# End of a layer rebuilt with read-outs from PSUM and ranks by quarters, and four drives of unit 0 made earlier

## The chip, the core and the metric

The kernel runs on one core of one Trainium2 chip. The metric is device time of one launch in microseconds (us), on that core. TensorE, VectorE, ScalarE and GpSimd each execute their own instruction stream in order; SyncE only starts DMAs here. The streams meet at semaphores.

## The reference, cut to what matters

One layer of a language model over 4 rows of 512 positions with 64 channels:

```python
h = tok(x, positions)                 # (4, 512, 64)
h = h + attn(layernorm(h))            # forward scan, norm, backward scan, plus a gated convolution
h = h + ffn(layernorm(h))
```

`tok` sums, over 512 bytes and 4 scales, `exp(-z*z/2) * cos(phase + 2*pi*z)` times an amplitude: per tile of 128 bytes an envelope, a wave, their product, and a matrix product into a field. `attn` is a selective state-space scan, `state = state * decay + drive` with `decay = exp(dt * A)` and `drive = dt * x * B`, read out by `y = sum_n state * C`, gated and projected; first forward, then on the flipped, normalised result. `ffn` ranks all 512 positions of a row by a router weight, keeps those of the top half and adds `weight * (gelu(x w1 + b1) w2 + b2)` for them.

## The kernel before, in words

Field. 16 tiles (4 per row). For each, VectorE prepares phases (`prepare`), ScalarE makes envelopes and sines, VectorE multiplies them (`multiply`, L1020), and TensorE sums four products into the field (L786). `DVE_ORDER` is a list written by hand: after the last `prepare`, VectorE makes products 11 to 15 and nothing else. ScalarE copies a row's finished field out of PSUM (`field_out`, L1133); its last one stands in ScalarE's order behind the sixth decay.

Scans. A unit is one row in one direction: 0 to 3 forward, 4 to 7 backward. A unit has 16 scan steps; step c = 16 * unit + 4 * m + g covers 128 lanes by 512 positions. For a step ScalarE makes the decay in PSUM (L1269), VectorE the drive (L990, `B` broadcast by TensorE into PSUM, times `dx_rep` in SBUF) and the scan (L1010), GpSimd the read-out (L1386, state times `c_rep`, both in SBUF), TensorE the sum over n (L774). The 32-row pieces of `dt` and `dt * x` are spread over 128 partitions by DMA from SyncE's queue (`spread_dt` L524, `spread_dtx` L541), those of `C` too (L552). VectorE makes drives two steps ahead of the scan (`LEAD_DX`), so unit 0 begins with three drives and then its first scan.

Small steps. Norms, projections and the feed-forward of other rows are put between the scan steps by `make_plan`: a table of (unit, slot) with names, worked through by every engine in its own order. Products of these steps share two PSUM banks in turn (`FILL`): a product waits until the one two before it has been read out.

End. The last read-out (step 127) is VectorE's (`last_readout`, L997), the three before it GpSimd's. Then, for the last row (v = 7): gate (L932), centering and projection (`ln3_center`), square and copy (L1215, L1216), variance, reciprocal root, `ln3_out`, router product, router copy (L1226), a load of ScalarE's gelu table (L1246), the router weights turned into columns (`ffn_col`, L707; `ffn_col_copy`, L1229), rank bits by quarters on VectorE (L957 to L960), the first half of the feed-forward (`ffn_up_a`, `ffn_up_b`; gelus L1250), the sum of the rank bits (L714, L715), mask (L948), the second half (`ffn_down`), output (L968, L974) and its DMA. The feed-forward of v = 5 and v = 6 lies among the last scan steps and among these.

Of the kernel before, what the change touches and what calls it, by code (L numbers as in the profile page):

```python
# [35 lines left out]
ST = SEQ // 128  # L36
# [30 lines left out]

LEAD_DECAY, LEAD_B, LEAD_DX = 2, 5, 2
# [30 lines left out]
def make_plan():  # L99
# [5 lines left out]
    def steps(v, u, s, *which):  # L105
        for k, n in which:
# [73 lines left out]
DVE_DRIVES = [c for c in range(UNITS * P_DIM) if not on_pool(c)]  # L180
# [12 lines left out]
def run(kind, *tiles):  # L193
# [21 lines left out]
    + run("multiply", 11, 12, 13, 14, 15))  # L215
# [3 lines left out]
SPREAD_AT = (11, 13)  # L219


def early(slots):
# [9 lines left out]
                "ffn_up": ["up0", "up1"], "ffn_up_a": ["up0"], "ffn_up_b": ["up1"], "ffn_down": ["y"]}  # L232
# [28 lines left out]
def build(nc, ids, w64, w128, pos, const, out):  # L261
    with ExitStack() as ctx:
# [129 lines left out]
        def evacuated(eng, product, v):  # L392
# [8 lines left out]
                 "lnsq lasthc rankbits ranksigns ranksq ties ahead out last_out bias diag skip yread outwc").split()  # L401
# [9 lines left out]
        s_pool_drive = sem("s_pool_drive")  # L411
        s_state = sem("s_state")
# [87 lines left out]
        def _(sp_):  # L500
# [25 lines left out]
            def spread_dtx(k):  # L526
                v, g = divmod(k, G)
                sp_.wait_ge(S["dtx"], v + 1)
                if k < RQ:
                    sp_.wait_ge(s_field, TILES if k == RQ - 1 else 10)  # L530
                    if k == RQ - 3:
                        sp_.wait_ge(s_decay, G)
                        sp_.wait_ge(s_drive, G)
# [42 lines left out]
        def _(pe):  # L576
# [71 lines left out]
            def small(name, v):  # L648
# [41 lines left out]
                elif name == "ln3_center":  # L690


                    pe.wait_ge(S["h1c"], b + 1)
                    pe.wait_ge(S["yread"], v + 1)
                    fill("m3", v, D, [(centering, h1_all[:, b, :]), (out_wc[:, 1, :], gated[:, 0, :])])
# [13 lines left out]
                elif name == "ffn_rank_sum" and v >= UNITS - 2:  # L709
                    pe.wait_ge(S["rankbits"], ST * (v - UNITS + 3))  # L710
                    k = FILL["rank", v]
                    pe.wait_ge(s_evac[k % 2], k // 2)
                    for t in range(ST):
# [3 lines left out]
                    last.then_inc(s_fill[k % 2], 1)  # L717
# [29 lines left out]
            def spread_B(k):  # L747

                v, m = divmod(k, M)
                if m == 0:  # L750
                    evacuated(pe, "B", v)
                if k >= 2:
                    pe.wait_ge(s_drive, drives_until(G * (k - 1) - 1))
                mm(b_rep[k % 2][:, :], sel[:, m, :], Bt[:, v % 2, :], start=True, stop=True).then_inc(s_brep, 1)  # L754

            def sum_n(c):
# [13 lines left out]
                if g % 2 == 0:  # L770
                    pe.wait_ge(s_hc, min(c + 2, UNITS * P_DIM - 1))
                    if c == UNITS * P_DIM - 2:
                        pe.wait_ge(S["lasthc"], 1)
# [39 lines left out]
        def _(ve):  # L813
# [161 lines left out]

            def drive_step(c):
                v, p = divmod(c, P_DIM)
                m, g = order(p)
                if on_pool(c):
                    return  # L980
                k, n = G * v + g, drives_until(c) - 1
                if c == 0:
                    ve.wait_ge(s_wave, TILES)
# [8 lines left out]
            def last_readout():  # L992

                c = UNITS * P_DIM - 1
                ve.wait_ge(s_crep[(M * UNITS - 1) % RW], 16 * PL * ((M * UNITS - 1) // RW + 1))
                ve.wait_ge(s_state, c + 1)
                v_.tensor_tensor(hc[c % RH], state[c % RS], c_rep[(M * UNITS - 1) % RW], ALU.mult).then_inc(S["lasthc"], 1)  # L997

            def scan_step(c):
                v, g = c // P_DIM, c % G  # L1000
                ve.wait_ge(s_decay, c + 1)
                if on_pool(c):
# [43 lines left out]
            jobs = {"prepare": prepare, "multiply": multiply, "constants": lambda _: later_constants(),  # L1046
# [4 lines left out]
            for u, s in CORE_SLOTS:  # L1051
                for name, v in PLAN.get((u, s), []):
                    small(name, v)
                if 0 <= u < UNITS:
# [7 lines left out]
                    if c == UNITS * P_DIM - 1:  # L1062
                        last_readout()
# [257 lines left out]
        def _(po):  # L1321
# [11 lines left out]
            def small(name, v):  # L1333
# [4 lines left out]
                elif name == "dtx_out":  # L1338
                    evacuated(po, "dt", v)
                    if v >= 2:  # L1340
                        po.wait_ge(s_drive, drives_until(P_DIM * (v - 2) + G - 1))
# [14 lines left out]
                elif name[:-1] == "pool_drive":  # L1356
# [4 lines left out]
                    if v >= 2:  # L1361
# [29 lines left out]
            for u, s in CORE_SLOTS:  # L1391
                for name, v in PLAN.get((u, s), []):
                    small(name, v)
                if 0 <= u < UNITS and (u, s) != (UNITS - 1, P_DIM - 1):
# [85 lines left out]
```

## Time and profile before

| | us |
|---|---|
| median of 3 runs | 383.42 (383.42 to 383.49) |
| the profiled execution | 385.84 |
| its span, first to last instruction | 383.8 |
| VectorE busy | 343.1 (89%) |
| TensorE busy | 319.3 (83%) |
| ScalarE busy | 313.5 (82%) |
| GpSimd busy | 234.9 (61%) |

Rows of a timeline give start, duration, engine (PE TensorE, DVE VectorE, ACT ScalarE, POOL GpSimd, SPq the DMA queue of SyncE), line of the kernel, operation, what is written from what, the shape, the count, and in brackets the idle time before it and what ended it. All times are from the start of the span. Buffers that share memory go by the first name, so a state can stand as `turn` or `env`.

### The profile page before, as it was taken

The page shows a single profiled execution, that of the slowest core. Times are in us where ns is not written, and L with a number is a line of the kernel's source. Part 1 is how long each engine was busy: PE and PEld are TensorE (multiplying, and loading weights), DVE is VectorE, ACT ScalarE, POOL GpSimd, SP SyncE. Part 2 cuts the span into 40 slices and gives each one's busy share as a digit, 9 for nine tenths or more (in the row PEclk, how much of TensorE's full clock was granted, in tenths as well). Part 3 has the DMA queues.
Part 4 walks back from the last instruction along what each step waited for, and adds up shares of the span by engine and source line. Part 5 has one row for each costly group of instructions (what it writes and reads, how often), then busy time and mean ns, then how long its engine had stood idle before and what let it go on. Part 6 is the DMA issues. An engine that isn't in the chain of part 4 may idle for free. (4 is left out here: it accounts for less than half of the span.)

```text
span 383.8 us, 3914 instructions
## 1 busy us (share of the span) xinstructions
PE 319.3 (83%) x969; PEld 91.1 (24%) x970; DVE 343.1 (89%) x454; ACT 313.5 (82%) x422; POOL 234.9 (61%) x194
## 2 busy tenths in 40 slices
PE   1969549697999999899899899759896888888665
PEld 1423213222322222222212222112221223213121
DVE  4899999999948999999999999969999887998752
ACT  5799996989999495996987979988967889695540
POOL 4100000004510488799999999998899999899220
PEclk9998859979999999999999999969999999999996
DMA  7500000000064347283293372661471661100000
GB/s 254 152 1 0 0 1 0 0 2 0 1 146 100 75 89 186 63 191 84 61 210 85 73 212 52 133 165 38 103 178 39 137 154 39 43 1 0 14 15 14
DMA packets 16790, 29.83 MB, mean 78 GB/s; under 512 B 3264, under 2 KB 3264, under 8 KB 16768
## 3 DMA queue, kind: packets, MB, share of 16 engines
q1 hardware_dynamic: 16768, 29.58, 31.7%
q8 instruction: 8, 0.13, 0.1%
q14 instruction: 14, 0.11, 0.1%
HBM read 3.88 MB, written 0.52 MB: 11 GB/s over the span
## 5 line engine op out<-in xcount | busy, mean ns | idle before, releaser
L1010 DVE TENSOR_TENSOR_SCAN turn<-bank,turn 128x512 f32<-128x512 f32 x128 | 153.9, 1216 | 9.3 <-ACT bank L1269 9.1
L1269 ACT ACTIVATE bank<-xd,neg_A 128x512 f32<-128x512 f32 x112 | 74.5, 682 | 16.0 <-DVE turn L1010 15.4
L1386 POOL TENSOR_TENSOR env<-turn,env 128x512 f32<-128x512 f32 x63 | 78.8, 1270 | 6.9 <-DVE turn L1010 4.3
L786 PE MATMUL bank<-env,amps 128*64 128x512 f32 x128 | 61.3, 632 | 5.1 <-DVE amps L917 4.9
L1337 POOL TENSOR_TENSOR xn<-hot,first_split 64x512 f32<-64x512 f32 x4 | 8.0, 2003 | 81.7 <-ACT first_split L1157 81.7
L990 DVE TENSOR_TENSOR turn<-bank,amps 128x512 f32<-128x512 f32 x83 | 55.6, 672 | 0.1
L1386 POOL TENSOR_TENSOR turn<-turn,amps 128x512 f32<-128x512 f32 x32 | 40.3, 1269 | 21.8 <-DVE turn L1010 19.7
L1121 ACT ACTIVATE env<-xd,neg_half 128x512 f32<-128x512 f32 x64 | 40.8, 711 | 3.5 <-PE bank L786 3.4
L1020 DVE TENSOR_TENSOR env<-env,turn 128x2048 f32<-128x2048 f32 x16 | 36.2, 2289 | 7.1 <-ACT turn L1129 7.1
L1386 POOL TENSOR_TENSOR turn<-turn,env 128x512 f32<-128x512 f32 x32 | 40.0, 1268 | 0.3 <-issue 0.3
L774 PE MATMUL bank<-env,const_sb 128*32 128x512 f32 x128 | 34.8, 622 | 5.0 <-POOL env L1386 4.1
L774 PE MATMUL bank<-turn,const_sb 128*32 128x512 f32 x128 | 32.7, 601 | 4.1 <-POOL turn L1386 4.1
L754 PE MATMUL bank<-hid,const_sb 128*128 128x512 f32 x64 | 36.0, 645 | 0.0
L645 PE MATMUL bank<-env,w_sb 128*128 128x512 f32 (+1 forms) x50 | 25.7, 619 | 6.2 <-ACT turn L1177 6.2
L1031 DVE TENSOR_SCALAR turn<-pos_sb,turn_at,turn_w 128x512 int32<-128x512 f32 x64 | 30.6, 545 | 0.0
L1129 ACT ACTIVATE turn<-turn 128x2048 f32<-128x2048 int32 x16 | 29.4, 1900 | 0.1
L786 PEld LDWEIGHTS bank<-env,amps 128*64 128x64 f32 x128 | 18.2, 146 | 47.0 <-issue 41.4
L645 PE MATMUL bank<-xn,w_sb 128*128 128x512 f32 x40 | 20.9, 623 | 7.8 <-POOL xn L1337 2.8
L1040 DVE TENSOR_SCALAR turn<-turn 128x2048 int32<-128x2048 int32 x16 | 19.6, 1228 | 0.2
L1363 POOL TENSOR_TENSOR turn<-env,amps 128x512 f32<-128x512 f32 x13 | 16.5, 1268 | 0.0
L990 DVE TENSOR_TENSOR turn<-bank,first_rest 128x512 f32<-128x512 f32 x24 | 16.2, 673 | 0.0
L754 PEld LDWEIGHTS bank<-hid,const_sb 128*128 128x128 f32 x64 | 9.5, 188 | 26.9 <-issue 15.8
(198 smaller groups left out, 488.8 us busy)
## 6 DMA issues: line engine op xcount, KB each, us to landing
env<-hid SPq DMA_DIRECT2D x96, 64.0 KB, 2.0
xd<-turn SPq DMA_DIRECT2D x24, 256.0 KB, 4.6
amps<-turn SPq DMA_DIRECT2D x24, 256.0 KB, 4.5
amps<-hid SPq DMA_DIRECT2D x32, 64.0 KB, 2.6
first_rest<-turn SPq DMA_DIRECT2D x8, 256.0 KB, 4.6
xd<-first_rest SPq DMA_DIRECT2D x4, 256.0 KB, 4.6
amps<-first_rest SPq DMA_DIRECT2D x4, 256.0 KB, 5.1
ids_sb<-ids SPq DMA_DIRECT2D x1, 768.0 KB, 6.3
```

Of the source, the lines that this page charges most:

```text
L645: last = mm(shared[k % 2][0:rows, 0:rhs.shape[-1]], lhsT, rhs, start=i == 0, stop=i == len(pairs) - 1)
L754: mm(b_rep[k % 2][:, :], sel[:, m, :], Bt[:, v % 2, :], start=True, stop=True).then_inc(s_brep, 1)
L774: mm(y_ps[32 * g:32 * g + 32, :], ssum, hc[c % RH], start=False, stop=m == M - 1, tile_position=(0, 32 * g)).then_inc(s_ysum, 1)
L786: last = mm(field_ps[b % 2][0:D, :], amps[:, j, s, :], env[:, j % RE, s, :], start=t == 0 and s == 0, stop=t == ST - 1 and s == SCALES - 1)
L990: v_.tensor_tensor(drive[n % RC], b_rep[(M * v + m) % 2][:, :], dx_rep[k % RQ], ALU.mult).then_inc(s_drive, 1)
L1010: v_.tensor_tensor_scan(state[c % RS], decay[c % RD][:, :], driven, 0.0, ALU.mult, ALU.add).then_inc(s_state, 1)
L1020: v_.tensor_tensor(env[:, j % RE, :, :], env[:, j % RE, :, :], turn[:, j % RT, :, :], ALU.mult).then_inc(s_wave, 1)
L1031: last = v_.tensor_scalar(fixed[:, s, :], pos_sb[:, j // ST, :], turn_at[:, j, s:s + 1], turn_w[:, j, s:s + 1], ALU.subtract, ALU.mult)
L1121: last = act(env[:, j % RE, s, :], xd2[:, j % RX, :], ACT.Exp, scale=neg_half[:, j, s:s + 1])
L1129: act(turn[:, j % RT, :, :], turn[:, j % RT, :, :].bitcast(I32), ACT.Sin, scale=TWO_PI / 2.0 ** 32).then_inc(s_sin, 1)
L1269: act(decay[c % RD][:, :], dt_rep[k % RP], ACT.Exp, scale=neg_A[:, v // BATCH, p:p + 1]).then_inc(s_decay, 1)
L1386: tt(hc[c % RH], state[c % RS], c_rep[k % RW], ALU.mult).then_inc(s_hc, 1)
```

## The change

Five edits.

1. Four drives of unit 0 are made by VectorE between products 11 and 12, into a buffer of their own (`pool_drive`, free by then); the scan of step 0 now waits for product 15. For this `dt * x` is spread before `dt` in unit 0, and TensorE broadcasts the first `B` after tile 9 and not after tile 11.
2. Steps 125 to 127 are read out by VectorE, with `C` broadcast by TensorE into PSUM (`spread_last_C`, put in slot 12 of unit 7).
3. `ln3_center` starts its first product ahead of the wait for the gate.
4. The gelu table of the last row is loaded behind the copy of the columns.
5. The rank sum of v = 7 takes the quarters as their bits come: three, then the first half of `ffn_down`, then the fourth, then the mask, then the second half. That of v = 6 waits by quarters too.

```diff
-                  (7, "ffn_table"), (8, "ffn_col"), (8, "ffn_col_copy"), (8, "ffn_gelu_a"),
+                  (8, "ffn_col"), (8, "ffn_col_copy"), (8, "ffn_table"), (8, "ffn_gelu_a"),
                   *((9, f"ffn_rank{t}") for t in range(ST)), (9, "ffn_up_b"), (9, "ffn_gelu_b"),
-                  (11, "ffn_rank_sum"), (11, "ffn_mask"), (12, "ffn_down"), (12, "ffn_out"))
+                  (11, "ffn_rank_a"), (11, "ffn_down_a"), (11, "ffn_rank_b"), (11, "ffn_mask"), (12, "ffn_down_b"), (12, "ffn_out"))
...
-    + run("multiply", 11, 12, 13, 14, 15))
+    + run("multiply", 11) + run("ahead_drive", *range(AHEAD))
+    + run("multiply", 12, 13, 14, 15))
...
-SPREAD_AT = (11, 13)
+SPREAD_AT = (9, 13)
...
-                ahead_of_dtx = RD2 if v == 0 else G
-                for g in range(ahead_of_dtx):
-                    spread_dt(k + g)
+                if v:
+                    for g in range(G):
+                        spread_dt(k + g)
                 for g in range(G):
                     spread_dtx(k + g)
-                for g in range(ahead_of_dtx, G):
-                    spread_dt(k + g)
+                if v == 0:
+                    for g in range(G):
+                        spread_dt(k + g)
...
+                    k = FILL["m3", v]
+                    pe.wait_ge(s_evac[k % 2], k // 2)
+                    mm(shared[k % 2][0:D, :], centering, h1_all[:, b, :], start=True, stop=False)
                     pe.wait_ge(S["yread"], v + 1)
-                    fill("m3", v, D, [(centering, h1_all[:, b, :]), (out_wc[:, 1, :], gated[:, 0, :])])
+                    mm(shared[k % 2][0:D, :], out_wc[:, 1, :], gated[:, 0, :], start=False, stop=True).then_inc(s_fill[k % 2], 1)
...
+                elif name == "ffn_down_a":
+                    evacuated(pe, "up0", v)
+                    k = FILL["y", v]
+                    pe.wait_ge(s_evac[k % 2], k // 2)
+                    mm(shared[k % 2][0:D, :], w128c("ffn_w2")[:, 0:D], ffh(v)[0], start=True, stop=False, skip_group_check=True)
...
+                    for t in {"a": range(ST - 1), "b": range(ST - 1, ST), "m": range(ST)}[name[-1]]:
+                        pe.wait_ge(S["rankbits"], ST * (v - UNITS + 2) + t + 1)
...
+            def spread_last_C():
+                evacuated(pe, "C", UNITS - 1)
+                k = M * UNITS - 2
+                pe.wait_ge(s_drive, drives_until(G * (k + 1) - 1))
+                mm(b_rep[k % 2][:, :], sel[:, M - 1, :], Ct[:, (UNITS - 1) % 2, :], start=True, stop=True).then_inc(S["lastcrep"], 1)
...
+                if (u, s) == (UNITS - 1, P_DIM - 4):
+                    spread_last_C()
                 for name, v in PLAN.get((u, s), []):
                     small(name, v)
...
+            def ahead_drive(g):
+                ve.wait_ge(s_wave, TILES - ST)
+                ve.wait_ge(s_brep, 1)
+                ve.wait_ge(s_dxrep[g], 16)
+                v_.tensor_tensor(pool_drive[:, g, :], b_rep[0][:, :], dx_rep[g], ALU.mult).then_inc(s_ahead_drive, 1)
...
-                v_.tensor_tensor(hc[c % RH], state[c % RS], c_rep[(M * UNITS - 1) % RW], ALU.mult).then_inc(S["lasthc"], 1)
+                ve.wait_ge(S["lastcrep"], 1)
+                ve.wait_ge(s_state, UNITS * P_DIM)
+                for c in range(UNITS * P_DIM - LAST_READ, UNITS * P_DIM):
+                    ve.wait_ge(s_ysum, c - RH + 1)
+                    v_.tensor_tensor(hc[c % RH], b_rep[(M * UNITS - 2) % 2][:, :], state[c % RS], ALU.mult).then_inc(S["lasthc"], 1)
```

`AHEAD` is 4 and `LAST_READ` 3. The rest of the diff moves waits to the new semaphores (`s_ahead_drive`, `lastcrep`) and counts.

## Rows read from the trace of the kernel before

**Rows 1.** Chain of waits that ended last: start, duration, what.
```profile
354.77 3.42 DVE env L997
369.29 1.28 ACT L1246
376.29 3.32 PE bank L645 x4
```

**Rows 2.** GpSimd's timeline, end.
```profile
355.14 2.48 POOL L1386 TENSOR_TENSOR env<-turn,env 128x512 f32<-128x512 f32 x2
```

**Rows 3.** VectorE's timeline, from the last field products into unit 0.
```profile
116.98 8.90 DVE L1020 TENSOR_TENSOR env<-env,turn 128x2048 f32<-128x2048 f32 x4 [7.11 <-ACT turn L1129]
125.92 1.89 DVE L990 TENSOR_TENSOR turn<-bank,amps 128x512 f32<-128x512 f32 x3
...
143.41 1.22 DVE L1010 TENSOR_TENSOR_SCAN turn<-bank,turn 128x512 f32<-128x512 f32 x1 [0.20 <-ACT bank L1269]
```

**Rows 4.** ScalarE's timeline: the last field copy.
```profile
134.58 0.59 ACT L1133 ACTIVATE h<-bank 64x512 f32<-64x512 f32 x1 [1.49 <-PE bank L786]
```

**Rows 5.** Busy time of stretches: length, PE, PEld, DVE, ACT, POOL, granted clock, DMA share, GB/s.
```profile
134.58:143.38 8.80, 8.36 (x28) 2.26 (x28) 8.64 (x11) 8.62 (x13) 7.04 (x6) 1.00 0.41 78
372.00:373.00 1.00, 0.51 (x2) 0.00 (x0) 1.00 (x5) 0.45 (x1) 0.00 (x0) 0.77 0.06 16
378.00:380.00 2.00, 1.60 (x2) 0.02 (x1) 0.36 (x1) 0.00 (x0) 0.00 (x0) 0.66 0.00 0
```

**Rows 6.** TensorE's timeline around field tiles 11 to 15.
```profile
118.10 1.13 PE L754 MATMUL bank<-hid,const_sb 128*128 128x512 f32 x2
119.42 7.05 PE L786 MATMUL bank<-env,amps 128*64 128x512 f32 x16 [0.20 <-DVE env L1020]
```

**Rows 7.** SyncE's timeline: issues of the four first spreads of dt * x.
```profile
108.05 5.39 SPq L541 DMA_DIRECT2D amps<-first_rest  x4
```

**Rows 8.** The last of these four: count, KB, us from issue to landing.
```profile
amps<-first_rest SPq DMA_DIRECT2D x1, 256.0 KB, 5.0
```

**Rows 9.** VectorE's timeline, end.
```profile
348.25 0.68 DVE L948 SCALAR_TENSOR_TENSOR env<-bank,pos_sb 64x512 f32<-64x512 f32 x1 [1.30 <-PE bank L732]
...
349.99 0.73 DVE L968 SCALAR_TENSOR_TENSOR env<-bank,w_sb,env 64x512 f32<-64x512 f32 x1
...
359.49 0.69 DVE L932 TENSOR_TENSOR env<-bank,env 128x512 f32<-128x512 f32 x1 [1.31 <-PE bank L774]
...
363.15 0.74 DVE L936 SCALAR_TENSOR_TENSOR h<-bank,w_sb,h 64x512 f32<-64x512 f32 x1
...
370.79 0.29 DVE L957 TENSOR_SCALAR turn<-turn,wcols 128x128 bf16<-128x128 f32 x1 [2.52 <-ACT wcols L1229]
```

**Rows 10.** TensorE's timeline, end.
```profile
348.05 1.88 PE L645 MATMUL bank<-pos_sb,w_sb 128*64 128x512 f32 x4
...
360.28 1.04 PE L645 MATMUL bank<-h,const_sb 128*64 128x512 f32 x2 [0.91 <-issue]
361.16 1.02 PE L645 MATMUL bank<-env,out_wc 128*64 128x512 f32 x2
...
364.50 0.38 PE L714 MATMUL bank<-turn,weights 128*64 128x512 bf16 x1
...
365.59 1.90 PE L645 MATMUL bank<-pos_sb,w_sb 128*64 128x512 f32 x4
...
369.41 0.38 PE L707 MATMUL bank<-const_sb,turn 1*128 1x1 f32 x4
371.38 1.13 PE L645 MATMUL bank<-xn,w_sb 128*128 128x512 f32 x2 [1.59 <-ACT turn L1250]
373.95 0.63 PE L714 MATMUL bank<-turn,weights 128*64 128x512 bf16 x1 [1.45 <-DVE turn L960]
```

**Rows 11.** ScalarE's timeline, end.
```profile
370.65 0.68 ACT L1250 ACTIVATE turn<-bank,w_sb 128x512 f32<-128x512 f32 x1
```

More of the change, by code:

```diff
@@ L66 @@
 RH = 8
+LAST_READ = 3
 LEAD_DECAY, LEAD_B, LEAD_DX = 2, 5, 2
@@ L177, in on_pool @@
     return v >= 1 and m == M - 1 and g < POOLED
-DVE_DRIVES = [c for c in range(UNITS * P_DIM) if not on_pool(c)]
+AHEAD = G
+DVE_DRIVES = [c for c in range(AHEAD, UNITS * P_DIM) if not on_pool(c)]
 def drives_until(c):
@@ L231 @@
                 "conv": ["cv"], "ffn_route": ["w"], "ffn_col": ["wc"], "ffn_rank_sum": ["rank"],
-                "ffn_up": ["up0", "up1"], "ffn_up_a": ["up0"], "ffn_up_b": ["up1"], "ffn_down": ["y"]}
+                "ffn_up": ["up0", "up1"], "ffn_up_a": ["up0"], "ffn_up_b": ["up1"], "ffn_down": ["y"],
+                "ffn_rank_a": ["rank"], "ffn_down_a": ["y"]}
 def number_fills():
@@ L400, in build @@
         names = ("rstd1 xn dtx rstd2 sc2 y1n cgelu h1c rstd3 xn3 hx "
-                 "lnsq lasthc rankbits ranksigns ranksq ties ahead out last_out bias diag skip yread outwc").split()
+                 "lnsq lasthc lastcrep rankbits ranksigns ranksq ties ahead out last_out bias diag skip yread outwc").split()
         S = {n: sem("s_" + n) for n in names}
@@ L411, in build @@
         s_pool_drive = sem("s_pool_drive")
+        s_ahead_drive = sem("s_ahead_drive")
         s_state = sem("s_state")
@@ L708, in small @@
                     last.then_inc(s_fill[k % 2], 1)
-                elif name == "ffn_rank_sum" and v >= UNITS - 2:
-                    pe.wait_ge(S["rankbits"], ST * (v - UNITS + 3))
+                elif name == "ffn_down_a":
[3 more added lines that the diff above has]
+                    mm(shared[k % 2][0:D, :], w128c("ffn_w2")[:, 0:D], ffh(v)[0], start=True, stop=False, skip_group_check=True)
+                elif name == "ffn_down_b":
+                    evacuated(pe, "up1", v)
+                    k = FILL["y", v]
+                    mm(shared[k % 2][0:D, :], w128c("ffn_w2")[:, D:2 * D], ffh(v)[1], start=False, stop=True,
+                       skip_group_check=True).then_inc(s_fill[k % 2], 1)
+                elif name in ("ffn_rank_a", "ffn_rank_b") or name == "ffn_rank_sum" and v == UNITS - 2:
                     k = FILL["rank", v]
-                    pe.wait_ge(s_evac[k % 2], k // 2)
-                    for t in range(ST):
+                    if name != "ffn_rank_b":
+                        pe.wait_ge(s_evac[k % 2], k // 2)
+                    for t in {"a": range(ST - 1), "b": range(ST - 1, ST), "m": range(ST)}[name[-1]]:
+                        pe.wait_ge(S["rankbits"], ST * (v - UNITS + 2) + t + 1)
                         mm(shared[k % 2][0:D, :], ones_bf, bits[t], start=t == 0, stop=False, skip_group_check=True)
@@ L716, in small @@
                                   stop=t == ST - 1, skip_group_check=True)
-                    last.then_inc(s_fill[k % 2], 1)
+                    if name != "ffn_rank_a":
+                        last.then_inc(s_fill[k % 2], 1)
                 elif name == "ffn_rank_sum":
@@ L1062, in _ @@
                     if c == UNITS * P_DIM - 1:
[L1063 removed]
+                        last_readouts()
         @block.scalar
@@ L1340, in small @@
                     if v >= 2:
-                        po.wait_ge(s_drive, drives_until(P_DIM * (v - 2) + G - 1))
+                        if v == 2:
+                            po.wait_ge(s_ahead_drive, AHEAD)
+                        else:
+                            po.wait_ge(s_drive, drives_until(P_DIM * (v - 2) + G - 1))
                     tt(dtx_of(v), dt_of(v), x_in(v), ALU.mult).then_inc(S["dtx"], 1)
@@ L1360, in small @@
                     po.wait_ge(s_dxrep[k % RQ], 16 * (k // RQ + 1))
-                    if v >= 2:
+                    if v == 1:
+                        po.wait_ge(s_state, AHEAD)
+                    else:
                         po.wait_ge(s_state, P_DIM * (v - 1) + (M - 1) * G + g + 1)
@@ L1393, in _ @@
                     small(name, v)
-                if 0 <= u < UNITS and (u, s) != (UNITS - 1, P_DIM - 1):
+                if 0 <= u < UNITS and u * P_DIM + s < UNITS * P_DIM - LAST_READ:
                     read_out(u * P_DIM + s)
```

32 lines of the change are left out of this document (18 added, 14 removed).

## The prediction

> **What bounds the kernel now.** I read the chain of waits first, then each engine's timeline at the two places that the diff touches, and last the granted clock there.
>
> The end is one serial chain. VectorE's single read-out takes 3.42 us [rows 1], and GpSimd's last two read-outs lie beside it until 357.62 [rows 2]. Then come the gate, the norm, the router, ScalarE's table load (1.28 us, on the chain [rows 1]), rank bits, rank sum and `ffn_down` (to 379.61 [rows 1]), with one engine at work and the others waiting. What is saved there counts in full.
>
> At the front VectorE sits idle for 7.11 us until product 12, because ScalarE's sines are late [rows 3]. Then it makes four products, three drives (1.89 us) and the first scan. This looks like time to be had. But scan 9 begins at 143.41 after an idle time of 0.20 that a decay on ScalarE ended [rows 3]. ScalarE gets there from its last field copy, at 134.58, which waited for TensorE's tile 15 [rows 4]. From there to 143.38 it is busy 8.62 of 8.80 us [rows 5]. So at scan 9 the bound is TensorE's field and then ScalarE, not VectorE.
>
> **The change part by part.** All times are of the profiled execution (385.84 us, span 383.8). The median of the runs shown is 383.42; I take the saving in us over from the one to the other.
>
> *Four drives made early.* They leave the path between product 15 and scan 0: three at 0.63 (1.89/3), and a fourth between the scans, so scan 0 can start some 1.8 us sooner. TensorE, though, starts tile 12 after product 12, idle 0.20 before it, and works through tiles 12 to 15 with the spread of the second B between them [rows 6]; none of that starts earlier. The field copy stays at 134.58, and behind it stand decays 6 onward, the table loads for the softplus of unit 1 and decays 8 and 9. VectorE reaches scan 9 earlier and waits. What passes is at most the 0.20 that it waited already, and ScalarE's own 0.18 of slack in that stretch. I take 0; above it stands 1.8 if ScalarE turns out not to hold it.
>
> The wait that is added: drive 3 waits for the fourth spread of dt * x, and behind it stand products 12 to 15, for which TensorE waits. Before, the four issues went out from 108.05 in 5.39 us, 1.35 each, so the last at about 112.1, and it landed 5.0 later, at 117.1 [rows 7, 8]. Two spreads of dt went ahead of them and now follow. The first issue can't go much sooner, since it waits for tile 9 of the field. Two fewer in the queue are worth up to 2 x 1.35, so the last lands between 114.4 and 117.1. I take the middle, 115.8: drive 3 ends at 116.4, before product 12 at 116.98, and costs nothing. At the late end it ends at 117.7, and all is 0.75 late. The spreads of dt, moved behind, are due for the decays of the first scans, after product 15 (116.98 + 8.90 = 125.88 [rows 3]). Four more issues of 1.35 behind 113.4 end at 118.8, and with 5.0 to land the last is there at 123.8. The spread of the first B moves from 118.10 to after tile 9, which delays tiles 10 and 11 by its 1.13; TensorE took that 1.13 just before the wait for product 12 [rows 6], so the sum up to there is the same.
>
> *Read-outs from PSUM.* Gone: 3.42 us of VectorE. Added: three products at, I say, 0.63 each, 1.89. That is the price of a drive, which has the same operands (PSUM times SBUF into SBUF, 128x512) [rows 3]. The upper bound is the one read-out that the trace has, 3.42 each. That row's operands are both in SBUF, and it ended 0.57 after GpSimd's last read-out [rows 1, 2], so it looks held up by GpSimd, which has nothing left to do there now. I keep 3.42 for a rival.
>
> Also added: TensorE broadcasts C in slot 12, after the rank sum of v = 5 and ahead of `ffn_down` of v = 5, 1.13 us long [rows 6]. This one is on the path. VectorE had waited 1.30 for that rank sum, and its L968 began at 349.99, as `ffn_down` ended (348.05 + 1.88) [rows 9, 10]. So L968, the last drive and scans 125 to 127 move back by 1.13 less the overlap of chained products, say 1.1. The read-outs then begin at 355.87 and end at 357.76, against 354.77 + 3.42 = 358.19. Saving: 0.43, not 1.5.
>
> *Centering ahead of the gate.* Before: gate 359.49 + 0.69 = 360.18, the first product of `ln3_center` at 360.28, the second at 361.16 [rows 9, 10]. After: the first runs while the gate runs, and the second follows the gate by the same 0.10. Saving: 0.88. Together 1.31. Next in line is a bank: the rank sum of v = 6 goes into the one that VectorE's L936 empties. L936 starts 3.66 after the gate (363.15 - 359.49), behind the rank bits of v = 6, and takes 0.74 [rows 9]. The gate now starts at 359.06, so L936 ends at 363.46, and the rank sum starts at 363.5, where it was at 364.50 [rows 10]. Of 1.31, 1.0 is left from here on to the router and its copy.
>
> *Table load moved.* The copy of the columns waited for the load until 370.57 [rows 1], while the columns were there at 369.41 + 0.38 = 369.79 [rows 10]. It can go 0.73 earlier. The rank bits, begun at 370.79 [rows 9], begin 1.73 earlier with the 1.0 and are done at about 372.17, not 373.90. The load now stands ahead of the first gelu. Copy 368.85 to 369.02, load to 370.30, gelu 0.68 [rows 11] to 370.98. `ffn_up_b` waits for that gelu's bank and, with 1.13 [rows 10], ends at 372.16. So what was hidden is now level with the bits: the rank sum can start at 372.15.
>
> *Quarters.* TensorE's orders are, from there, three quarters, half of `ffn_down`, the fourth quarter, the other half. Before they were four quarters, then both halves, from 373.95 to 379.61 without a gap [rows 1, 10]. Splitting saves little by itself, because the bits are all there when TensorE arrives. The same work starts at 372.15 in place of 373.95: 1.80 saved in all. The mask is hidden behind the second half. `ffn_down_a` wants the second gelu read out of its bank (372.9), and the three quarters end about then.
>
> *The clock.* The granted clock fell from 2.4 to 1.2 GHz within 372 to 373 (mean 0.77 of full) and came back within 378 to 380 (0.66) [rows 5]. TensorE had been idle for 1.59 us before `ffn_up_b` and 1.45 after it [rows 10]. At 1.2 GHz the rank sum and `ffn_down` took 379.61 - 373.95 = 5.66; the same pair for v = 6 at 2.4 GHz took 365.59 + 1.90 - 364.50 = 2.99 [rows 10]. So the low level costs 2.67 there. After the change TensorE has a longer gap ahead of `ffn_up_b` (columns to 368.79, next 371.03: 2.24) and no gap behind it. I expect the fall at the same time, 372.5. Then some 0.4 us of the sum's work is done at the high level that was done at the low one, worth another 0.4. The clock's return may come in the last half, for up to 0.8 more; I don't count it.
>
> A rule that speaks against the change stands in the Trainium skill, "TensorE: Matmul & The Clock Gate", section "What's actually happening": the throttled clock is the default, and only activity releases it. By that the longer gap would bring the low clock before `ffn_up_b`; the rival below has its price. The trace agrees that the clock fell around gaps of 1.59 and 1.45; it doesn't show a gap of 2.24 at this place.
>
> Sum: 1.80 + 0.4 = 2.2 us; 383.42 - 2.2 = 381.2.
>
> **The rivals.**
> - *The front pays too.* The 1.8 us of drives come through, if ScalarE's stretch after the field copy shrinks. For it: VectorE is the busiest engine. Against: the copy waits for TensorE, and ScalarE is full after it [rows 4, 5]. 383.42 - 4.0 = 379.4.
> - *The clock stays up.* TensorE's work from `ffn_up_b` on has no gap now. Then 2.67 more is saved than 1.80, so 4.5: 378.9. Against: the longer gap ahead.
> - *The clock falls before `ffn_up_b`.* At the ratio 5.66/2.99 that product takes 2.1 in place of 1.13, the sum starts at 373.2, all of it at 1.2 GHz: 0.75 saved, 382.7.
> - *The fourth spread of dt * x lands late.* At 117.1, product 12 is 0.75 late, and so are tile 12, tile 15 and the field copy. 2.2 - 0.75 = 1.45: 382.0.
> - *Slower: read-outs from PSUM cost what the old one cost.* If 3.42 is the price of a read-out there and not of GpSimd's company, three take 10.26, 8.4 more than in my sum: 383.42 - 2.2 + 8.4 = 389.6. It decides for slower from 1.36 us each ((2.2 + 1.89)/3). Against: 0.63 for a drive with the same kinds of operands.
>
> **How the numbers follow.** My forecast 0.50 (own range 380.4 to 381.7); front pays 0.10; clock stays up 0.12; clock falls early 0.11; spread late 0.12; slow read-outs 0.05. The range 379.2 to 382.7 leaves out most of the second rival on one side and the last on the other. A measurement of this kernel can tell about 0.2%, 0.77 us, from no change. The early fall of the clock lies on that bound, and I count it as the same for the most part: faster 0.85, within 0.2% 0.10, slower 0.05.
>
> **What would show it.** Front: scan 0 at about 126.0, product 12 still at about 117, the field copy still at 134.6, more idle time of VectorE before scans 6 to 9, and scan 9 within 0.3 of 143.4. If scan 9 comes at 141.6, I am wrong there. End: L968 of v = 5 later by about 1.1; three read-outs of 0.63 in a row, the gate near 359.1; the second centering product 0.1 after the gate; bits from about 369.1; the table load between column copy and gelu; `ffn_up_b` near 371; no gap in TensorE's work from then on; and the stretch from 372 on tells by its granted clock which of the three clock cases it is. The prediction fails if the read-outs are far from 0.63, or if TensorE's order puts a new wait between the quarters and the halves.

## The result, and the profile after

The changed kernel takes 379.62 us (median of 4 runs: 379.20, 379.48, 379.77, 386.60), the one before 383.46 in the same set (383.42 to 383.49, 4 runs); the ratio is 0.9869, 95% interval 0.9822 to 0.9916. The run at 386.60 had the lowest mean clock (0.945) and is left out of that ratio. The forecast was 381.2, a gain of 2.2; found was 3.8 by the medians and 5.0 by the ratio (3.2 to 6.8 by its interval). The profiled execution took 379.20 us with a span of 377.3, against 385.84 and 383.8.

VectorE's timeline of the changed kernel, front and end (start, duration, engine, line, operation, what is written from what; brackets: idle before, and what ended it):

```profile
110.88 0.69 DVE L1014 TENSOR_TENSOR turn<-bank,amps 128x512 f32<-128x512 f32 x1 [0.82 <-DMA amps<-first_rest]
...
114.92 0.69 DVE L1014 TENSOR_TENSOR turn<-bank,amps 128x512 f32<-128x512 f32 x1 [1.05 <-DMA amps<-first_rest]
115.52 8.89 DVE L1064 TENSOR_TENSOR env<-env,turn 128x2048 f32<-128x2048 f32 x4
124.46 2.34 DVE L1054 TENSOR_TENSOR_SCAN turn<-bank,turn 128x512 f32<-128x512 f32 x2
...
139.50 1.22 DVE L1054 TENSOR_TENSOR_SCAN turn<-bank,turn 128x512 f32<-128x512 f32 x1 [1.22 <-ACT bank L1313]
...
141.79 1.22 DVE L1054 TENSOR_TENSOR_SCAN turn<-bank,turn 128x512 f32<-128x512 f32 x1 [0.48 <-ACT bank L1313]
...
346.04 0.68 DVE L982 SCALAR_TENSOR_TENSOR env<-bank,pos_sb 64x512 f32<-64x512 f32 x1 [1.30 <-PE bank L754]
...
348.96 0.74 DVE L1002 SCALAR_TENSOR_TENSOR env<-bank,w_sb,env 64x512 f32<-64x512 f32 x1 [1.10 <-PE bank L652]
...
353.75 1.89 DVE L1036 TENSOR_TENSOR env<-bank,turn 128x512 f32<-128x512 f32 x3
356.95 0.69 DVE L966 TENSOR_TENSOR env<-bank,env 128x512 f32<-128x512 f32 x1 [1.31 <-PE bank L806]
...
366.90 0.88 DVE L991 TENSOR_SCALAR turn<-turn,wcols 128x128 bf16<-128x128 f32 x1 [1.76 <-ACT wcols L1273]
...
373.91 0.68 DVE L1008 TENSOR_TENSOR env<-env,h 64x512 f32<-64x512 f32 x1
```

At the front the drives stand in the old idle time and scan 0 follows the four products; but before scans 8 and 9 (139.50 and 141.79) VectorE now waits 1.22 and 0.48 for a decay of ScalarE, where scan 9 waited 0.20 [rows 3]. The drives' time has become idle time. At the end three read-outs take 0.63 each, where one took 3.42 [rows 1], and L1002 (L968 before) waits 1.10 for the `ffn_down` that C's broadcast pushed back.

TensorE's timeline, end:

```profile
345.94 1.13 PE L785 MATMUL bank<-hid,const_sb 128*128 128x512 f32 x2
...
356.76 1.07 PE L703 MATMUL bank<-h,const_sb 128*64 128x512 f32 x2
357.70 1.07 PE L705 MATMUL bank<-env,out_wc 128*64 128x512 f32 x2
...
361.37 0.40 PE L735 MATMUL bank<-turn,weights 128*64 128x512 bf16 x1
...
366.29 0.38 PE L717 MATMUL bank<-const_sb,turn 1*128 1x1 f32 x4
368.92 1.13 PE L652 MATMUL bank<-xn,w_sb 128*128 128x512 f32 x2 [2.26 <-ACT turn L1294]
369.98 0.40 PE L735 MATMUL bank<-turn,weights 128*64 128x512 bf16 x1
...
370.92 1.04 PE L723 MATMUL bank<-turn,w_sb 128*64 128x512 f32 x2
371.80 0.38 PE L735 MATMUL bank<-turn,weights 128*64 128x512 bf16 x1
...
372.07 1.02 PE L727 MATMUL bank<-turn,w_sb 128*64 128x512 f32 x2
```

The centering (356.76) runs beside the gate and its second product starts 0.75 after the gate starts, where it was 1.67 [rows 9, 10]. From `ffn_up_b` (368.92) on TensorE has no gap, and a quarter takes 0.38 to 0.40, where it took 0.63 [rows 10].

ScalarE's timeline, end; and the windows of the end (columns as in [rows 5]):

```profile
366.70 0.17 ACT L1273 ACTIVATE wcols<-bank 128x4 f32<-128x4 f32 x1 [0.56 <-PE bank L717]
366.89 1.28 ACT L1290 ACT_TABLE_LOAD   x1
368.19 0.69 ACT L1294 ACTIVATE turn<-bank,w_sb 128x512 f32<-128x512 f32 x1
```
```profile
370.00:372.00 2.00, 2.00 (x10) 0.86 (x10) 0.61 (x2) 0.69 (x1) 0.00 (x0) 1.00 0.00 0
372.00:374.00 2.00, 1.10 (x4) 0.20 (x2) 1.51 (x3) 0.00 (x0) 0.00 (x0) 1.00 0.00 0
```

The table load stands behind the column copy, and the granted clock is 1.00, the 2.4 GHz level, where it fell before (0.77 over 372 to 373 [rows 5]).

In GpSimd's timeline this add now lies beside the first rank bit, which took 0.88 and had taken 0.29 [rows 9]:

```profile
366.44 1.26 POOL L1418 TENSOR_TENSOR h<-h,xn 64x512 f32<-64x512 f32 x1
```

Differences of start times, stage by stage, of the profile before, of the one after, and of a second profile of the changed kernel (the run a1_whole below, 380.88 us):

| stage | before | after | gained | again | forecast |
|---|---|---|---|---|---|
| start to product 12 | 116.98 | 115.52 | 1.46 | -0.25 | 0 |
| product 12 to scan 9 | 26.43 | 26.27 | 0.16 | 0.15 | 0 to 0.20 |
| scan 9 to the mask of v = 5 | 204.84 | 204.25 | 0.59 | 0.61 | 0 |
| mask of v = 5 to the gate | 11.24 | 10.91 | 0.33 | 0.34 | 0.43 |
| gate to rank sum of v = 6 | 5.01 | 4.42 | 0.59 | 0.59 | 0.57 |
| that to the column copy | 6.07 | 5.33 | 0.74 | 0.74 | 0.73 |
| column copy to rank sum of v = 7 | 3.38 | 3.28 | 0.10 | 0.09 | 0.07 |
| rank sum to the last sum (before L974) | 6.46 | 3.93 | 2.53 | 2.53 | 0.4 |

The four end stages ahead of the last give 1.76 where 1.80 was forecast. The last gives 2.53: 5.66 at 1.2 GHz [rows 1, 10] became 3.1 at 2.4 GHz.

The first and third rows are no work of the change. The first is the field at another granted clock (over 40 to 60 it was 0.66 in the trace of before, 0.74 in that after and 0.66 again in a1), and it turns round in the second profile. Over the 17 profiles of this text product 12 starts anywhere from 115.45 (f2) to 119.36 (g4), and in the three of the changed kernel alone (after, a1, g3) from 115.52 to 117.35.

The third is the stretch from 250 to 264, whose granted clock was 0.76 in the trace of before and 0.88 in that after; it was 0.88, too, in the profiles of f1, f2 and f3 below, which have no part of the change. In all 17 the row is 204.77 to 204.84 where that clock was 0.76 and 204.20 to 204.27 where it was 0.88. So up to 4.5 us of a run's time (3.9 and 0.6) hang on stages whose work no edit here changes, and a run's mean clock holds theirs as well as the end's: a1 has 0.964 and g1 below has 0.958, both with a high clock at the end. The windows of that stretch, before, then after, then f1:

```profile
250.00:264.00 14.00, 10.35 (x22) 2.05 (x24) 10.94 (x12) 11.29 (x18) 13.71 (x12) 0.76 0.47 117
```
```profile
250.00:264.00 14.00, 11.97 (x32) 2.62 (x32) 12.10 (x14) 11.57 (x19) 13.47 (x12) 0.88 0.39 102
```
```profile
250.00:264.00 14.00, 11.48 (x30) 2.59 (x32) 11.61 (x13) 11.58 (x18) 13.49 (x11) 0.88 0.40 106
```

### The profile page after: what moved, and what is told of

It is laid out like the page before. It is cut to its first block and busy times, and to the rows that moved or that the text cites. A ratio compares the mean times of both kernels' runs of the same rounds, so it can differ in the third digit from the quotient of the medians.

```text
span 377.3 us, 3921 instructions
## 1 busy us (share of the span) xinstructions
PE 313.7 (83%) x972; PEld 89.8 (24%) x972; DVE 342.3 (91%) x456; ACT 313.4 (83%) x422; POOL 226.4 (60%) x192
## 5 line engine op out<-in xcount | busy, mean ns | idle before, releaser
L1435 POOL TENSOR_TENSOR env<-turn,env 128x512 f32<-128x512 f32 x61 | 76.2, 1270 | 7.4 <-DVE turn L1054 4.7
L818 PE MATMUL bank<-env,amps 128*64 128x512 f32 x128 | 58.4, 607 | 5.1 <-DVE amps L951 4.9
L1381 POOL TENSOR_TENSOR xn<-hot,first_split 64x512 f32<-64x512 f32 x4 | 5.5, 1362 | 82.4 <-ACT first_split L1201 82.4
L1028 DVE TENSOR_TENSOR turn<-bank,amps 128x512 f32<-128x512 f32 x79 | 52.5, 664 | 0.5 <-PE bank L779 0.5
L1075 DVE TENSOR_SCALAR turn<-pos_sb,turn_at,turn_w 128x512 int32<-128x512 f32 x64 | 32.5, 570 | 0.0
L818 PEld LDWEIGHTS bank<-env,amps 128*64 128x64 f32 x128 | 17.3, 140 | 44.3 <-issue 39.0
```

What stands on the lines that cost most here:

```text
L818: last = mm(field_ps[b % 2][0:D, :], amps[:, j, s, :], env[:, j % RE, s, :], start=t == 0 and s == 0, stop=t == ST - 1 and s == SCALES - 1)
L1028: v_.tensor_tensor(drive[n % RC], b_rep[(M * v + m) % 2][:, :], dx_rep[k % RQ], ALU.mult).then_inc(s_drive, 1)
L1075: last = v_.tensor_scalar(fixed[:, s, :], pos_sb[:, j // ST, :], turn_at[:, j, s:s + 1], turn_w[:, j, s:s + 1], ALU.subtract, ALU.mult)
L1435: tt(hc[c % RH], state[c % RS], c_rep[k % RW], ALU.mult).then_inc(s_hc, 1)
```

## The experiments

Each kernel ran in turn with the kernel before on the same chip; the ratio and its interval are against that. Medians of before differ between these sets (384.44, 385.09, 386.04 and 386.08 us, each over 11 to 35 runs, from 382.42 to 387.57), and so does its mean granted clock per run (0.973 in the shortest, 0.948 to 0.949 in the longest). So kernels are compared by their ratios, and steps by differences inside one profile.

**The front alone.** e1_front_only is before with edit 1, e2_end_only the changed kernel without it:

```diff
-    + run("multiply", 11, 12, 13, 14, 15))
+    + run("multiply", 11) + run("ahead_drive", *range(AHEAD))
+    + run("multiply", 12, 13, 14, 15))
```

> The kernel before with edit 1 alone (four drives between products 11 and 12, dt * x spread ahead of dt, first B after tile 9). Theory (TensorE's tile 15 and then ScalarE hold unit 0): scan 0 starts with product 15's end, but scan 9 starts 26.2 to 26.5 us after product 12 does, as before (143.41 - 116.98 = 26.43), and the time is within 0.5 us of the kernel before. Rival (the drives were on the path): scan 9 24.6 after product 12, the time 1.8 less.

> The whole change without edit 1. Theory: as fast as the whole change (379.5) within 0.5 us, because all of the saving lies behind the last scans. Rival (front pays too): 1.8 us slower than the whole change, 381.3.

e1: 384.47, ratio 0.9997 (0.9967 to 1.0027). e2: 382.04, ratio 0.9926 (0.989 to 0.9961). VectorE's timeline of e1:

```profile
134.36 0.69 DVE L1002 TENSOR_TENSOR turn<-bank,amps 128x512 f32<-128x512 f32 x1 [0.51 <-PE bank L762]
139.69 1.22 DVE L1027 TENSOR_TENSOR_SCAN turn<-bank,turn 128x512 f32<-128x512 f32 x1 [1.22 <-ACT bank L1286]
141.99 1.22 DVE L1027 TENSOR_TENSOR_SCAN turn<-bank,turn 128x512 f32<-128x512 f32 x1 [0.48 <-ACT bank L1286]
```

The idle times are those of the changed kernel, and from product 12 (115.72) to scan 9 it is 26.27; in e2, with the old front, 26.43 (115.64 to 142.07). The front is worth 0.16, and TensorE's field and ScalarE hold the rest; the interval of e1 leaves no room for the rival's 1.8. e2 was expected within 0.5 of the whole and was not: by the ratios it is 1.4 to 2.2 us worse than the three sets of the whole (0.9869, and a1 and g3 below), with intervals that overlap. No profile shows why. In e1, whose end is that of before, the clock fell again, as TensorE's timeline shows (0.63 a quarter):

```profile
372.49 0.63 PE L719 MATMUL bank<-turn,weights 128*64 128x512 bf16 x1 [1.44 <-DVE turn L968]
...
374.62 3.46 PE L650 MATMUL bank<-turn,w_sb 128*64 128x512 f32 x4
```

In e2, whose end is new, it stayed high.

**The clock alone.** f1_before_filled is before with two products that nobody reads, one in each gap around `ffn_up_b`; a2_whole_filled is the changed kernel with two such products in its gap of 2.26; a1_whole is the changed kernel again.

```diff
+                    if v == UNITS - 1:          # behind the columns (a2: twice)
+                        mm(bank[0][0:D, :], centering, h1_all[:, 0, :], start=True, stop=True)
...
+                    if i == 1:                  # f1 only: behind ffn_up_b
+                        mm(bank[0][0:D, :], centering, h1_all[:, 0, :], start=True, stop=True)
```

> The kernel before with two products that nothing reads (64x512, f32), one behind the columns of v = 7 and one behind ffn_up_b, in TensorE's gaps of 1.59 and 1.45 us. Theory (the gaps let the clock fall there): the clock stays at 2.4 GHz to the end, rank sum and ffn_down take 3.0 and not 5.66, and the end is 2.7 us shorter. Rival (where the clock falls doesn't hang on these gaps): 5.66 as before, the time unchanged.

> The whole change once more, for its spread beside the kernel before. Theory (the clock's fall in the last stretch is a matter of chance in both kernels, and the gap ahead of ffn_up_b lets it in): the executions fall into groups some 2.5 us apart, about 379.5 and 382, and the median of many is 1.5 to 3 below the kernel before. Rival (without gaps behind ffn_up_b the clock stays up for good): nearly all executions at 379 to 380, 4.5 to 5 below the kernel before.

> The whole change with two products that nothing reads (64x512, f32, 0.9 us each) between the columns of v = 7 and ffn_up_b, in TensorE's gap of 2.26 us. Theory (the gap lets the clock fall): the group near 382 is gone, the median is 379 to 380. Rival (the slower executions come from elsewhere): the same groups as without the products.

f1: 382.03, ratio 0.9929 (0.9897 to 0.9961), 2.7 us less for work that is of no use. TensorE's timeline of f1:

```profile
369.69 1.13 PE L645 MATMUL bank<-xn,w_sb 128*128 128x512 f32 x2 [0.59 <-ACT turn L1254]
370.74 1.07 PE L744 MATMUL bank<-h,const_sb 128*64 128x512 f32 x2
372.26 0.40 PE L716 MATMUL bank<-turn,weights 128*64 128x512 bf16 x1 [0.44 <-DVE turn L964]
...
373.37 1.88 PE L645 MATMUL bank<-turn,w_sb 128*64 128x512 f32 x4
```

Rank sum and `ffn_down` take 2.99 (372.26 to 375.25) where they took 5.66. a1: 380.95, ratio 0.9885 (0.9844 to 0.9925); a2: 381.25, ratio 0.9898 (0.9862 to 0.9935). In the changed kernel filling the gap buys nothing that can be measured. a1 fits neither of its forecasts: its gain is 4.4 and not 1.5 to 3, and its runs lie between 379.8 and 381.8, two of the six under 380. Its profiled run, 380.88, kept the high clock to the end, so a run of 381 is no sign of a fall there; and a2, with the gap filled, still has runs of 382.06 and 383.46. What sets these runs apart comes, at least in part, from elsewhere.

**Which gap.** f2_first_gap keeps only the first of f1's two products, f3_second_gap only the second.

> The kernel before, with one product that nobody reads (64x512, 0.9 us) added in TensorE's gap between the columns and ffn_up_b, and nothing in the gap behind ffn_up_b. With one product in each gap the median was 2.7 us below before and the last products kept the high clock. Theory A (the gap ahead of ffn_up_b is the one that lets the clock go): ffn_up_b 1.13 us, rank sum and ffn_down about 3.0 us at the high level, median about 2.5 below before. Theory B (the gap behind ffn_up_b is needed for the fall, which is what the change closes): the clock still falls around 372 in the profile, rank sum and ffn_down take about 5.6 us, median within 0.6 of before.

> The kernel before, with one product that nobody reads (64x512, 0.9 us) added in TensorE's gap behind ffn_up_b, and nothing in the gap ahead of it (1.6 us). It closes the gap that the change closes by its earlier bits and its quarters, and leaves the other. Theory B (the gap behind ffn_up_b decides): rank sum and ffn_down take about 3.0 us, median about 2.5 below before. Theory A (the gap ahead of it decides): the clock falls as before, rank sum and ffn_down take about 5.6 us, median within 0.6 of before. If both this and the kernel with the first gap filled lie about 2.5 below, either gap alone is survived and only the two together let the clock go.

f2: 385.79, ratio 0.9986 (0.9954 to 1.0018). f3: 383.75, ratio 0.9953 (0.9928 to 0.9977), 1.8 us less. The medians lean to the gap behind `ffn_up_b`, but the two intervals overlap. Half of f2's 12 runs had a mean clock under 0.96, as 45% of the 89 of before had (f3: 2 of 12); as a1 and g1 show, that is no count of falls at the end. An estimate: the slowest half of f2 lies 5.2 to 6.2 above its fastest run, more than the 4.5 that field and middle gave in any profile, so there the end was probably at the low clock; f3's range is 3.8. The profiles don't bear this out, for in both the clock stayed high; f2's one was its shortest run (span 379.1, mean clock 0.976). TensorE's timeline of f2, with the gap of 1.44 open and quarters at 0.40, then of f3, with the gap of 1.60 open:

```profile
371.84 0.40 PE L716 MATMUL bank<-turn,weights 128*64 128x512 bf16 x1 [1.44 <-DVE turn L962]
...
372.95 1.88 PE L645 MATMUL bank<-turn,w_sb 128*64 128x512 f32 x4
```
```profile
369.68 1.13 PE L645 MATMUL bank<-xn,w_sb 128*128 128x512 f32 x2 [1.60 <-ACT turn L1252]
...
372.25 0.40 PE L714 MATMUL bank<-turn,weights 128*64 128x512 bf16 x1 [0.44 <-DVE turn L962]
```

So with either gap open the clock can stay up, and which of the two matters more isn't shown. The 17 profiles taken together lean the other way from the medians. The clock fell at the end in five of them (before, e1, e4, e5, g4), and each of these has a gap of 1.59 to 2.27 ahead of `ffn_up_b` (in before and e1 the fall came only behind that product, which still took 1.13). Six others with such a gap kept it (f3, after, a1, g3, e2, e3), and so did all six in which that gap is 0.84 or less (f1, f2, a2, g1, g2, b1).

**The quarters.** e3_whole_ranks is the changed kernel without edit 5. g4_whole_ranks_filled_behind adds to e3 a half product that nobody reads in the gap behind `ffn_up_b`, g2_whole_ranks_filled two products in the gap ahead of it; g3_whole_again is the changed kernel beside them.

```diff
-                  (11, "ffn_rank_a"), (11, "ffn_down_a"), (11, "ffn_rank_b"), (11, "ffn_mask"), (12, "ffn_down_b"), (12, "ffn_out"))
+                  (11, "ffn_rank_sum"), (11, "ffn_mask"), (12, "ffn_down"), (12, "ffn_out"))
```

> The whole change, but with the rank sum of v = 7 in one piece behind all four quarters and both halves of ffn_down behind it, as before. Theory (the quarters save nothing by themselves): the work from the first rank product to the end of ffn_down still begins about 370 to 370.6 and takes 3.0 at 2.4 GHz; total within 0.6 us of the whole change. Rival (the quarters are what fills TensorE and keeps its clock up): the clock falls in the last stretch, the work takes 5.7, the time is 2.5 more.

> The changed kernel once more, to be compared with the next two on the same chip. Its ratio to before was 0.9869 and 0.9885 so far; expected again 4 to 5 us below before, and in the profile no gap of TensorE behind ffn_up_b and the clock high from there to the end.

> The changed kernel without the quarters (edit 5), with one half product that nobody reads (64x256, about 0.5 us) in the gap of 0.61 us between ffn_up_b and the rank sum; the gap of 2.26 ahead of ffn_up_b stays. Theory (the quarters pay because they close the gap behind ffn_up_b): the median comes within 1 us of the whole, 0.6 above it by structure. Rival (what the quarters save beside the 0.56 isn't that gap): it stays some 2.5 above the whole, as without the product.

> The changed kernel without the quarters (edit 5), with two products that nobody reads (64x512 each) in the gap of 2.26 us ahead of ffn_up_b; the gap of 0.61 behind it stays. Theory (the gap behind decides): some 2 us or more above the whole, as without the products. Rival (the long gap ahead lets the clock go in the runs that aren't profiled, and filling it is enough): 0.6 above the whole.

e3: 383.42, ratio 0.9965 (0.9932 to 0.9997). g3: 381.71, 0.9891 (0.9847 to 0.9934). g4: 382.18, 0.9893 (0.9842 to 0.9945). g2: 380.57, 0.9891 (0.9838 to 0.9943). TensorE's timeline of e3:

```profile
371.74 1.13 PE L651 MATMUL bank<-xn,w_sb 128*128 128x512 f32 x2 [2.26 <-ACT turn L1281]
373.47 0.40 PE L723 MATMUL bank<-turn,weights 128*64 128x512 bf16 x1 [0.61 <-DVE turn L981]
...
374.58 1.88 PE L651 MATMUL bank<-turn,w_sb 128*64 128x512 f32 x4
```

At the same high clock e3 starts its rank sum 3.96 after the column copy (369.51), the changed kernel 3.28, and it ends `ffn_down` 0.56 later. By the ratios it loses more than that to the whole, 2.8 to 3.7 us, with intervals that hardly meet; and with either gap filled the ratio is that of the whole again. So it looks as if what the quarters save beside 0.56 were the clock. This is argued and not shown: e3's one profile kept the high clock, and the whole never ran in e3's set, where e2, whose end is that of the whole, is only 1.5 us better than e3 (0.9926, intervals overlap). That it must be the gap behind `ffn_up_b` was my theory, and g2 is against it: filling the one ahead served as well.

**C's broadcast and the read-outs.** e4_c_later broadcasts C one slot later; e5_reads_from_sbuf has no broadcast, and its three read-outs take `c_rep` from SBUF as before; g1_c_later_filled is e4 with the two products of a2.

```diff
-                if (u, s) == (UNITS - 1, P_DIM - 4):
+                if (u, s) == (UNITS - 1, P_DIM - 3):
```

> The whole change with the broadcast of C one slot later (slot 13, behind ffn_down of v = 5). Theory (its 1.05 holds VectorE there): L968 of v = 5 follows the scan without the idle time of 1.10, the gate comes 1.0 to 1.1 sooner after that row's mask, the end likewise. Rival (TensorE is the bound there anyway, through the router and ffn_up of v = 6): the sums of the last steps wait for ffn_up, the gate is within 0.3 of where it was.

> The whole change, but VectorE's three read-outs take C from SBUF (c_rep) as the old one did, and the broadcast of C by TensorE is gone. Theory (the 3.42 of the old read-out was GpSimd's work beside it): the three take about 0.7 each, at most one of them longer while GpSimd's add of v = 5 ends; with no broadcast L968 of v = 5 doesn't wait, so the gate is about 0.9 sooner than in the whole change. Rival (a read-out from SBUF costs 3.4 on VectorE by itself): 10.3 for the three, 8 us slower.

> The changed kernel with C's broadcast one slot later (13 in place of 12), and with two products that nobody reads in TensorE's gap ahead of ffn_up_b. Without the products this move brought the gate 1.03 us sooner in its profile, and the clock was low from ffn_up_b to the fourth quarter. Theory: the move is worth 1.0 us and the low clock ate it; filled, ffn_up_b takes 1.13, the last product ends about 1.0 sooner than in the changed kernel, counted from the mask of v = 5, and the median is about 379.9 where the changed kernel's was 380.95 (4.0 to 5.5 below before). Rival: the slot itself costs something later, and filled it stays within 0.5 of 381.8.

e4: 381.85, ratio 0.9921 (0.9884 to 0.9958). e5: 382.15, 0.9917 (0.9885 to 0.995). g1: 382.02, 0.9886 (0.985 to 0.9922). VectorE's timeline of e4, where L1002 no longer waits and the gate comes 9.87 after the mask, not 10.91:

```profile
347.86 0.68 DVE L982 SCALAR_TENSOR_TENSOR env<-bank,pos_sb 64x512 f32<-64x512 f32 x1 [1.30 <-PE bank L754]
...
349.59 0.72 DVE L1002 SCALAR_TENSOR_TENSOR env<-bank,w_sb,env 64x512 f32<-64x512 f32 x1
...
357.73 0.69 DVE L966 TENSOR_TENSOR env<-bank,env 128x512 f32<-128x512 f32 x1 [1.48 <-PE bank L806]
```

And that of e5, three read-outs with both operands in SBUF, with the shortest, middle and longest of the three in ns behind it:

```profile
353.17 2.16 DVE L1034 TENSOR_TENSOR env<-turn,env 128x512 f32<-128x512 f32 x3
```
```profile
L1034 DVE TENSOR_TENSOR env<-turn,env x3: 679/680/955, 353.2 to 354.6; 128x512 f32<-128x512 f32 x3
```

So 3.42 was GpSimd's company: without it the same operation takes 0.68, and 0.96 where it began 0.40 before GpSimd's last add ended (353.57). The broadcast's place costs 1.0, and both kernels get 0.9 to 1.0 back by the gate (e5: 9.98 after the mask). They didn't come out ahead, and in the profile of each the clock was low when `ffn_up_b` began, behind the gap. TensorE's timeline of e4, then of e5:

```profile
369.71 2.07 PE L652 MATMUL bank<-xn,w_sb 128*128 128x512 f32 x2 [2.26 <-ACT turn L1294]
371.71 0.64 PE L735 MATMUL bank<-turn,weights 128*64 128x512 bf16 x1
```
```profile
368.62 2.08 PE L652 MATMUL bank<-xn,w_sb 128*128 128x512 f32 x2 [2.26 <-ACT turn L1292]
```

This is the rival "the clock falls before `ffn_up_b`", with its price for that product: 2.07, forecast 2.1. By the third quarter the clock was high again, so the fall cost e4 1.38 from the column copy to the last sum (8.59 against 7.21 after), more than the 1.04 gained at the gate. In the Trainium skill, "TensorE: Matmul & The Clock Gate", section "What's actually happening", activity is what releases the clock. That rule fits these rows. But with the same 2.26 the clock stayed high in the profiles of after, a1, g3, e2 and e3, and fell in e4 and e5 (and, with 2.27, in that of g4, which is its longest run, 387.00). g1 has the gap filled (0.40 left), its `ffn_up_b` took 1.13 and it is 1.06 shorter than a1 from the mask of v = 5 to the last L1005, which is a1's L1002 (26.03 against 27.09), as the theory had it; its ratio equals a1's, so the 1.0 isn't shown in whole runs.

**A version that follows from it.** b1_best: C in slot 13, the gelu table loaded where ScalarE waits for `ln3_out`, and GpSimd's last residual sum a slot earlier, away from the first rank bit.

```diff
-                  (4, "ln3_rstd"), (5, "ln3_out"), (6, "ffn_route"), (6, "residual"), (7, "ffn_up_a"), (7, "ffn_route_copy"),
-                  (8, "ffn_col"), (8, "ffn_col_copy"), (8, "ffn_table"), (8, "ffn_gelu_a"),
+                  (4, "ln3_rstd"), (5, "ln3_out"), (5, "ffn_table"), (5, "residual"), (6, "ffn_route"), (7, "ffn_up_a"), (7, "ffn_route_copy"),
+                  (8, "ffn_col"), (8, "ffn_col_copy"), (8, "ffn_gelu_a"),
...
-                if (u, s) == (UNITS - 1, P_DIM - 4):
+                if (u, s) == (UNITS - 1, P_DIM - 3):
```

> The changed kernel with three moves: C's broadcast in slot 13; the gelu table load of the last row ahead of the router copy, where ScalarE waits for ln3_out; and GpSimd's last residual sum one slot earlier, away from the first rank bits. Expected by structure: gate 1.0 us sooner counted from the mask of v = 5; the gap ahead of ffn_up_b about 0.9 in place of 2.26, as the table load (1.28) no longer stands between the column copy and the first gelu; the first rank bit 0.29 in place of 0.88. Together 1.6 to 1.9 below the changed kernel, with the clock high to the end: median about 379.2, 5 to 6 below before. Rival: the table load meets another wait (the router copy comes 1.0 late behind it) and gives back what it saves: then about 380.

379.79, ratio 0.9828 (0.9798 to 0.9859): 6.6 us below before and the lowest ratio here, though its interval still overlaps those of the changed kernel. Its timeline, VectorE and then TensorE:

```profile
368.66 0.29 DVE L991 TENSOR_SCALAR turn<-turn,wcols 128x128 bf16<-128x128 f32 x1 [1.76 <-ACT wcols L1273]
...
373.65 0.74 DVE L1002 SCALAR_TENSOR_TENSOR env<-bank,w_sb,env 64x512 f32<-64x512 f32 x1 [0.18 <-PE bank L727]
```
```profile
369.25 1.13 PE L652 MATMUL bank<-xn,w_sb 128*128 128x512 f32 x2 [0.84 <-ACT turn L1294]
```

The gap is 0.84, the first bit 0.29 again, and from the mask of v = 5 (348.85) to the last L1002 it is 24.80, 2.29 less than in a1, more than the 1.6 to 1.9 expected. The load met no other wait: the router copy behind it still waited 1.24 for TensorE. The three moves were not run one by one; in this profile the gate gives 1.05 of the 2.29, and the way from the column copy to the rank sum 1.43; 0.19 goes again behind that, where the third quarter waits for its bits.

## Why the prediction was wrong

*The step that failed* is the last: "I expect the fall at the same time, 372.5. Then some 0.4 us of the sum's work is done at the high level". The term was 2.5 (table, last row), for the clock didn't fall: the end ran at 2.4 GHz in all three profiles of the changed kernel (after, a1, g3), and f1 gives the price by itself, 2.99 in place of 5.66 for the same work. I had both signs in hand, a longer gap ahead of `ffn_up_b` and none behind it, gave the longer one the weight, and built the sum on a fall at a fixed time. The runs show a level that changes from one execution to the next: at a gap of 2.26 the clock stayed up in five profiles and fell in e4 and e5, whose work behind the gate is that of the changed kernel. Which gap decides is not shown. In before, filling the gap ahead does nothing in the median and filling the one behind gains 1.8, but the intervals overlap, and the profiles lean to the gap ahead. The rival "the clock stays up" is what happened; it said 378.9, from the median shown, at a chance of 0.12. Filling both gaps of before gains 2.7 with no step of the change; the structure's 1.9 (1.76 and 0.16) and that make 4.6, beside 4.2 to 5.0 by the three ratios of the changed kernel (0.9891, 0.9885, 0.9869).

*The structure* came out to within 0.04. *Front:* worth 0.16, and "ScalarE holds it" is shown by e1. Scan 9 came at 141.79, near the 141.6 that I had named as the sign of being wrong; but all of the field came 1.46 sooner in that run, and in a1 scan 9 is at 143.51. The drives were level with the sines: drive 3 waited for its spread until 114.92 (forecast 115.8), and product 12 followed without idle, 0.08 later than in kernels with the old front, where it comes 2.01 after its sines start (113.43 here; 0.29 later in g2, the most); in a1 0.60 was left before product 12. *Read-outs:* 0.63 each, as taken; L1002 waits 1.10 (forecast 1.1), and e4 confirms that the slot is the reason. The gate gained 0.33, not 0.43. *Centering:* 0.92 for 0.88; with the gate, 0.92 to the rank sum of v = 6, which the bank held to 1.0 in the forecast. *Table load:* 0.74 for 0.73, and `ffn_up_b` is what the rank sum follows.

*Quarters* "save little by themselves" was too low: 0.56 by e3. The reason is a cost that I had missed. The first rank bit took 0.88 because the earlier bits met GpSimd's add, which ended at 367.70, and the bit at 367.78. So the bits ended at 370.61, 0.63 after the rank sum's start; without quarters that delay counts.

*The size of the base.* 383.4 was at the short end of what before does: over 89 runs its median is 385.3. The terms were read from a run of 385.84 with a low clock at the end and taken off a base of shorter runs, whose clock at the end no profile shows. The gain depends on which runs are drawn.

*Open:* why the same gap lets the clock go in one run and not in another; whether the short runs of before (382.4, mean clock 0.973) keep it high at the end, since no profile caught one (an estimate: f2's profile is before with the earliest field of the 17 and a high end, 381.07, and with 2.67 for a low end it would be 383.7, so the shortest probably do); and why e2's and g1's whole runs don't show what their profiles do, which the spread of field and middle may hide.

## What to carry to other kernels

On a chain where one engine works at a time, price the clock as a term of its own: the last products before the end cost 5.66 at the low level and 3.0 at the high one, a difference larger than any step of the change saved (0.92 at most). The length of a gap alone didn't tell the level here, so give the fall a chance and not a time, and price it by filling the gaps with unread products (f1). Compare stages inside profiles where other stages, here the field, spread whole runs by more than the term. When work is moved earlier, look at what the other engines have in flight at the new time.

## What I had not expected

A VectorE operation that reads SBUF alone can be held by GpSimd's work until that ends: 0.88 in place of 0.29 for a 128x128 comparison, 3.42 in place of 0.68 for a 128x512 product with both operands in SBUF (e5). VectorE's scans, with one operand in PSUM, took 1.2 beside the same engine. One program's runs differ by 5 us with its mean granted clock (before: 382.42 at 0.973, 387.21 at 0.949), more than most edits are worth.
